# A vision tower on eight cores: the third norm by rows, its quantisation by halves, and a last projection whose weight pieces are turned by DMA

### What is the reference?

```python
h = h + attention(layernorm(h))                    # 32 heads, causal
h = h + low_rank_ffn(layernorm(h))                 # 1024 -> 256 -> 2 x 2752 -> 256 -> 1024
h = h + (layernorm(h) @ weight.T + bias)           # 1024 x 1024, the "last projection", wl
h = h + mx_ffn(layernorm(h))

def _layernorm(x, axis=-1, eps=1e-05):
    m = jnp.mean(x, axis=axis, keepdims=True)
    v = jnp.var(x, axis=axis, keepdims=True)
    return (x - m) / jnp.sqrt(v + eps)

def mx_qdq(x, s_bits=3, e_bits=4, group=32):       # along the last axis
    amax = max(abs(x)) of each group of 32
    scale = exp2(floor(log2(amax)) - 7)            # a power of two
    q = round x / scale to 4 exponent and 3 mantissa bits
    return q * scale

g = mx_qdq(x) @ mx_qdq(w_gate).T                   # 2752 x 1024
u = mx_qdq(x) @ mx_qdq(w_up).T
out = mx_qdq(silu(g) * u) @ mx_qdq(w_down).T       # 1024 x 2752
```

### What does the change do?

The pieces of the last projection are now turned by DMA transposes, as those of the attention stage are, so no weight piece is left for TensorE behind the last projection. The second block's step takes two pieces and the last block's step none. The third norm's sums are no longer broadcast over the partitions: three products with one column each (`row_sums`) give the sums per row, the first six blocks' ahead of the last block's, and the reciprocal root is worked out on tiles of 128x3 (`row_norm`). `hT` itself is turned to rows without its mean taken off; ScalarE takes the mean off as it reads PSUM. The reciprocal root goes into the group maxima and the inverse scales. The quantisation runs over the lower and the upper 512 channels of both sequences one after the other, with GpSimd scaling the upper half, and the first two blocks' gate and up products are split in the same way. Declarations, semaphores and the unscaled form of the quantisation that the later layers keep are left out of the diff.

```diff
--- before
+++ after
@@ -133,7 +133,7 @@
         put(("ffn", f), 0 if f == NF // 2 else 1)
     put(("v2",), 0)
     for m in range(KD):
-        put(("wl", m), 1 if m else 2)
+        put(("wl", m), (2, 2, 1, 1, 1, 1, 1, 0)[m])
     put(("end",), PIECES + ROUND_LAG)
     return at
@@ -151,7 +151,12 @@
 def by_dma(p):
-    return POINTS["att", 0][0] <= p + ROUND_LAG < POINTS["att", GROUPS - 1][1]
+    return any(POINTS[point][0] <= p + ROUND_LAG < POINTS[point][1] for point in POINTS if point[0] in ("att", "wl"))
+def dma_before(p):
+    return max((q for q in range(p % 2, p, 2) if by_dma(q)), default=None)
 def pe_turns_before(p):
@@ -161,7 +166,7 @@
 def turns_most(point):
-    if point[0] == "att" or point[0] == "wl":
+    if point[0] == "att":
         return 0
     return PIECES if point == ("end",) else {"v": 2, "v2": 3}.get(point[0], 1)
@@ -368,10 +376,11 @@
     ca, at = view(work, at, [NB, NS])
     cb, at = view(work, at, [NB, NS])
-    pz = mem.region("pz", 2 * KR * T * 4)
+    pz = mem.region("pz", 2 * KR * T * 4 + 16)
     pT, at = view(pz, 0, [KR, T])
     zT, at = view(pz, at, [KR, T])
-    yqT, _ = view(pz, 0, [KD, T], BF16)
+    yq_by_sequence, _ = view(pz, 0, [KD, NB, L + 1], BF16)
+    yqT = yq_by_sequence.rearrange("p k b w -> p k (b w)")[:, :, 0:T]
     A, _ = view(pz, 0, [2, NB, NS])
     ln_by_sequence = mem.sb("ln_t", [P, 6, NB, L + 1])
@@ -416,6 +426,11 @@
     P1 = ps[:, 0:2].rearrange("p k (m h) -> p (k m) h", h=L)
     P2 = ps[:, 2:4].rearrange("p k (m h) -> p (k m) h", h=L)
+    row_before, row_h, row_sq = (ps[:, n, 0:2 * (NB + 1)] for n in (SUM, SQS, PVB))
+    y_scale_p = ps[:, QB, 0:NB * G32 + HG]
+    y_inverse_p = ps[:, QB, 128:128 + NB * G32 // 2].rearrange("p (b g) -> p b g", b=NB)
+    Y_BANKS = ((2, 3), (0, 1))
     def rows_bank(n):
         return Q_BANKS[n % 3] if n < 4 else G_BANKS[n % 2]
@@ -569,9 +590,10 @@
         def turn(p):
             w, f, m = piece_of(p)
-            assert f is None
+            n = (w + P - 1) // P
             sp.wait_ge(sem["q_done"], p + 1)
-            sp.dma_start_transpose(wgu[:, m], dq[:, p % 2]).then_inc(dma_turned[p % 2], 16)
+            sp.dma_start_transpose(wgu[:, m] if f is None else wd[:, f:f + n, P * m:P * m + P], dq[:, p % 2, 0:n * P])\
+                .then_inc(dma_turned[p % 2], 16)
         for p in range(XS):
             piece(p)
@@ -735,8 +757,10 @@
         for m in range(KD):
             add_block(3, m)
             steps("wl", m)
-        centre(3)
-        steps("end")
+        pool.wait_ge(sem["y_scales"], 1)
+        pool.wait_ge(sem["y_centred"], 4)
+        x = y_half(1)
+        pool.tensor_tensor(x, x, per_group_of(yin), ALU.mult).then_inc(sem["y_scaled"], 1)
         for f in range(NF):
             n = block_rows(f)
@@ -771,9 +795,9 @@
                     exponent_of(v, amax).then_inc(sem["q_max"], 1)
                     v.drain()
                 if old >= 0 and by_dma(old):
-                    if by_dma(old - 2):
-                        v.wait_ge(*turned(old - 2))
+                    if dma_before(old) is not None:
+                        v.wait_ge(*turned(dma_before(old)))
                     v.tensor_tensor(by_group(dq[:, old % 2, 0:n]), by_group(q8[:, old % 2, 0:n]),
                                     per_group(size_p[:, old % 3, 0:n // MG]), ALU.mult).then_inc(sem["q_done"], 1)
                 elif old >= 0:
@@ -1097,19 +1121,16 @@
                                    ALU.add, ALU.mult).then_inc(sem["unit_dve"], 1)
             steps("ffn", f)
         with_norm("v2", B2, 2)
-        with_norm("wl", BL, 3)
-        steps("end")
-        def mx_quant(*jobs, rstd=None):
+        for m in range(KD):
+            steps("wl", m)
+            residual("wl", m, BL)
+        def mx_quant(*jobs):
             for read, done, x, rows_, n, sc, xf, x8, xq in jobs:
                 group_max(v, x, sc[0:rows_, 0, 0:n])
             v.drain()
-            if rstd is not None:
-                for (read, done, x, rows_, n, sc, xf, x8, xq), factor in zip(jobs, rstd):
-                    v.tensor_scalar(sc[0:rows_, 0, 0:n], sc[0:rows_, 0, 0:n], factor, None, ALU.mult)
-                v.drain()
             for read, done, x, rows_, n, sc, xf, x8, xq in jobs:
                 exponent_of(v, sc[0:rows_, 0, 0:n])
             v.drain()
@@ -1133,26 +1149,103 @@
             for read, done, x, rows_, n, sc, xf, x8, xq in jobs:
                 v.tensor_tensor(by_group(xq), by_group(x8), per_group(sc[0:rows_, 1, 0:n]), ALU.mult).then_inc(sem[done], 1)
-        for p in range(2):
-            v.wait_ge(*turned(max(q for q in range(p, PIECES, 2) if by_dma(q))))
-        v.drain()
-        v.wait_ge(sem["r_turned"], 2)
-        v.tensor_copy(rcol[:], ps[:, SQS, 0:NB * P].rearrange("p (b l) -> p b l", b=NB)[:, :, 0])
-        v.drain()
-        v.wait_ge(sem["y_turned"], NB + 1)
-        mx_quant(*(("a_read", "y_quant", ps[:, 2 * b:2 * b + 2].rearrange("p a (g e) -> p (a g) e", e=MG), P, D // MG,
-                    qsc[:, b], xs[:, b], q8[:, b], dq[:, b]) for b in range(NB)),
-                 ("a_read", "y_quant", by_group(ps[0:KD, SUM, 0:P]), KD, HG, csc, cls_f[0:KD], cls_8[0:KD], cls_q[0:KD]),
-                 rstd=(rcol[:, 0:1], rcol[:, 1:2], r[0:KD, CLS:CLS + 1]))
+        def row_norm():
+            h, sq_, mean, minus, t, a, s = (row[:, n] for n in range(7))
+            v.memset(ysc, 0.0)
+            v.wait_ge(sem["row_before"], 1)
+            v.tensor_copy(row[:, 0:2].rearrange("p n b -> p (n b)"), row_before).then_inc(sem["row_copied"], 1)
+            v.drain()
+            v.wait_ge(sem["row_sums"], 1)
+            v.tensor_tensor(mean, h, row_h[:, 0:NB + 1], ALU.add)
+            v.drain()
+            v.tensor_scalar(minus, mean, -1.0, None, ALU.mult).then_inc(sem["row_mean"], 1)
+            v.tensor_tensor(t, mean, mean, ALU.mult)
+            v.wait_ge(sem["row_sums"], 2)
+            v.tensor_tensor(sq_, sq_, row_sq[:, 0:NB + 1], ALU.add)
+            v.drain()
+            v.scalar_tensor_tensor(a, t, EPS, sq_, ALU.subtract, ALU.subtract)
+            v.drain()
+            v.tensor_scalar(a, a, -EPS, 0.5, ALU.min, ALU.mult)
+            v.drain()
+            v.tensor_scalar(t.bitcast(I32), a.bitcast(I32), 1, None, ALU.logical_shift_right)
+            v.drain()
+            v.tensor_scalar(s.bitcast(I32), t.bitcast(I32), -1.0, float(RSQRT_GUESS), ALU.mult, ALU.add)
+            for c in (1.5, 1.25):
+                v.drain()
+                v.tensor_tensor(t, s, s, ALU.mult)
+                v.drain()
+                v.tensor_tensor(t, t, a, ALU.mult)
+                if c == 1.25:
+                    v.tensor_scalar(s, s, 1.5, None, ALU.mult)
+                    v.drain()
+                    v.scalar_tensor_tensor(t, t, 5.0 / 3, t, ALU.add, ALU.mult)
+                v.drain()
+                v.scalar_tensor_tensor(s, t, c, s, ALU.add, ALU.mult)
+            v.drain()
+            return s
+        def y_quantised(s):
+            amax, size, inverse = (ysc[:, n] for n in range(3))
+            both = NB * G32
+            rows_of = [x[:, 0:both].rearrange("p (b g) -> p b g", b=NB) for x in (amax, size, inverse)]
+            cls_of = [x[0:KD, both:both + HG] for x in (amax, size, inverse)]
+            scale_rows = y_scale_p[:, 0:both].rearrange("p (b g) -> p b g", b=NB)
+            low, high = slice(0, G32 // 2), slice(G32 // 2, G32)
+            each = s[:, 0:NB, None]
+            v.wait_ge(sem["y_centred"], 2)
+            group_max(v, y_half(0), rows_of[0][:, :, low])
+            v.wait_ge(sem["y_centred"], 4)
+            group_max(v, y_half(1), rows_of[0][:, :, high])
+            v.wait_ge(sem["y_centred"], 5)
+            group_max(v, by_group(cls_f[0:KD]), cls_of[0])
+            v.drain()
+            v.tensor_tensor(rows_of[0], rows_of[0], each.to_broadcast((P, NB, G32)), ALU.mult)
+            v.tensor_scalar(cls_of[0], cls_of[0], s[0:KD, NB:NB + 1], None, ALU.mult)
+            v.drain()
+            exponent_of(v, amax)
+            v.drain()
+            scale_of(v, amax, size)
+            scale_of(v, amax, y_scale_p)
+            v.drain()
+            inverse_of(v, size, inverse)
+            v.drain()
+            v.tensor_tensor(yin, rows_of[2][:, :, high], each.to_broadcast((P, NB, G32 // 2)), ALU.mult)\
+                .then_inc(sem["y_scales"], 1)
+            v.tensor_tensor(y_inverse_p, rows_of[2][:, :, low], each.to_broadcast((P, NB, G32 // 2)), ALU.mult)
+            v.tensor_scalar(cls_of[2], cls_of[2], s[0:KD, NB:NB + 1], None, ALU.mult)
+            v.drain()
+            x = y_half(0)
+            v.tensor_tensor(x, x, per_group_of(y_inverse_p), ALU.mult)
+            v.tensor_tensor(by_group(cls_f[0:KD]), by_group(cls_f[0:KD]), per_group(cls_of[2]), ALU.mult)
+            v.drain()
+            limited(v, q8[:, 0:NB, 0:512], xs[:, 0:NB, 0:512])
+            limited(v, cls_8[0:KD], cls_f[0:KD])
+            v.drain()
+            def dequantised(half, groups):
```

(130 more changed lines are left out.)

### What does the profiler show before the change?

One profiled execution on the slowest core, in us unless ns is written; L12 is line 12 of the kernel. 1 busy time (PEld: TensorE's weight loads), 2 busy tenths in 40 slices (PEclk: granted clock), 3 DMA queues, 4 the chain that ended last, 5 costly groups with the idle time before them and its releaser, 6 DMA issues.

```text
span 587.1 us, 10369 instructions; the slowest of 8 cores (578.8 to 587.1 us)
## 1 busy us (share of the span) xinstructions
PE 460.7 (78%) x3054; PEld 382.5 (65%) x3054; DVE 452.3 (77%) x842; ACT 182.4 (31%) x396; POOL 259.0 (44%) x342
## 2 busy tenths in 40 slices
PE   0156658988899999968998788897799447998877
PEld 0145546877788888856876666685577326787745
DVE  4988778999788888856898689999469977277841
ACT  3744320543233333331222433342210006222210
POOL 3755701666744444423694456655625840000000
PEclk9977986997788888865997899999789875899989
DMA  6500001477997778733782286776607000000001
GB/s 174 170 0 1 4 1 36 130 228 245 246 189 199 172 185 172 192 92 99 214 235 83 89 253 226 239 233 211 205 27 222 28 1 1 2 2 1 2 18 55
DMA packets 37685, 71.62 MB, mean 122 GB/s; under 512 B 19968, under 2 KB 21248, under 8 KB 37632
## 3 DMA queue, kind: packets, MB, share of 16 engines
q1 hardware_dynamic: 37632, 70.98, 42.4%
HBM read 65.72 MB, written 1.05 MB: 114 GB/s over the span
## 4 chain that ended last, share of the span: by engine, by line
PE 34%; DVE 25%; DVEq 12%; issue 10%; DMA 8%; POOL 5%; ACT 4%; SPq 0%; ACTq 0%; POOLq 0%
PE ps L1485 17%; DVEq L769 7%; DMA quant<-wgu 4%; DVE quant L285 4%; DVE quant L281 4%; PE ps L1781 4%; PE ps L1603 3%; PE ps L1627 2%; DMA quant<-wd 2%; POOL quant L680 2%; PE ps L1614 2%; PE ps L1465 1%; DVE quant L267 1%; DMA ring<-v 1%; POOL mx_weights L542 1%
## 5 line engine op out<-in xcount | busy, mean ns | idle before, releaser
L680 POOL TENSOR_TENSOR quant<-quant 128x1024 f32<-128x1024 f32 (+1 forms) x67 | 123.8, 1847 | 9.9
L1485 PE MATMUL ps<-yT_t,ring 128*128 128x257 f32 x416 | 110.2, 428 | 2.2 <-DVE hT_t L1027 2.2
L1485 PEld LDWEIGHTS ps<-yT_t,ring 128*128 128x128 f32 x416 | 88.7, 218 | 17.7 <-issue 3.1
L285 DVE TENSOR_REDUCE quant<-quant 128x32 f32<-128x1024 f32 (+1 forms) x67 | 78.6, 1173 | 3.6 <-DMA quant<-wgu 2.6
L272 POOL TENSOR_SCALAR quant<-quant 128x32 int32<-128x32 int32 (+1 forms) x67 | 22.3, 333 | 132.3 <-DVE quant L267 131.3
L1485 PE MATMUL ps<-mx_weights,ring 128*128 128x257 f32 x256 | 67.0, 420 | 1.9 <-DVE mx_weights L990 1.0
L1485 PE MATMUL ps<-pz,ring 128*128 128x257 f32 (+1 forms) x208 | 55.4, 408 | 12.4 <-DVE pz L1089 4.5
L784 DVE TENSOR_TENSOR mx_weights<-quant,ps 128x1024 bf16<-128x1024 fp8e4 (+2 forms) x59 | 60.1, 1030 | 4.7
L281 DVE TENSOR_SCALAR quant<-quant 128x1024 fp8e4<-128x1024 f32 (+3 forms) x81 | 61.7, 762 | 2.6 <-POOL quant L680 1.3
L1485 PEld LDWEIGHTS ps<-mx_weights,ring 128*128 128x128 f32 x256 | 52.8, 212 | 11.3 <-issue 2.8
L1485 PEld LDWEIGHTS ps<-pz,ring 128*128 128x128 f32 (+1 forms) x208 | 40.7, 202 | 23.9 <-issue 17.8
(11 more groups left out here) (249 smaller groups left out, 840.4 us busy)
## 6 DMA issues: line engine op xcount, KB each, us to landing
quant<-wgu SPq DMA_DIRECT2D x43, 512.0 KB, 3.9
quant<-wd SPq DMA_DIRECT2D x16, 512.0 KB, 4.6
ring<-v SPq DMA_DIRECT2D x12, 512.0 KB, 6.6
ring<-wv SPq DMA_DIRECT2D x8, 512.0 KB, 11.3
ring<-wq SPq DMA_DIRECT2D x8, 512.0 KB, 4.5
ring<-wk SPq DMA_DIRECT2D x8, 512.0 KB, 4.3
ring<-wo SPq DMA_DIRECT2D x8, 512.0 KB, 3.9
ring<-wl SPq DMA_DIRECT2D x8, 512.0 KB, 5.2
```

Of the source, the lines that this page charges most:

```text
L285: return v.tensor_reduce(amax, x, AX.X, ALU.max, apply_absolute_value=True)
L680: pool.tensor_tensor(x, x, per_group(inverse), ALU.mult).then_inc(sem["q_scaled"], 1)
L1485: last = pe.matmul(unit_bank(kind, m)[0:rows_, 0:T], lhs(k), rhs(k), start=k == ks[0], stop=k == ks[-1])
```

### How long did it take before?

| | before |
|---|---|
| median of 3 executions | 588.03 us (582.01 to 588.49) |
| the profiled execution | 588.6 us |
| its span, on the slowest core (core 2) | 587.1 us |
| spans of the eight cores | 578.8 to 587.1 us |
| busy: PE, PEld, DVE, ACT, POOL | 460.7, 382.5, 452.3, 182.4, 259.0 us |
| mean granted clock, die 0 and die 1 | 0.862 and 0.879 |

### Did it help?

The kernel needs nearly the same time, 0.36% more.

The changed kernel takes 589.05 us (median of 20 executions, 585.26 to 591.79) against 587.86 us before (20 executions, 582.01 to 589.89). The ratio is 1.0036 with a 95% interval of 1.0019 to 1.0052: 1 to 3 us slower, by a change that was forecast to gain six. (The ratios here leave out executions in which one die ran slower than the other at a lower clock.) The profiled execution's span is 589.3 us on core 3 (587.1 before, on core 2).

What follows compares the result with a forecast made beforehand. The prediction took one serial chain, 25.7 us from last residual to first gate product, mostly VectorE's, as the bound. First product at about 19 us, 5 us gained by the second block's end; 588 less 5 to 7 gave 581.8, range 576 to 587.

Steps and rivals of the forecast that it cites:

- The last projection's pace, set by VectorE and GpSimd, stays.: In the last projection, ahead of the gap: the pace was to stay as it was, with no gain or loss.
- The rival: Last projection: DMA transposes share the weights' queue, nine steps each wait 0.7 us longer, 589 us; no chance of its own.
- First product at about 19 us: Gap before the gate products: the first product starts about 19 us behind the last residual rather than 25.7.
- 2.6 for the arithmetic: Third norm's root on 128x3 instead of 257 columns: thirteen steps take about 3.3 us, 2.6 us less.
- 1.5 for a wait: Between norm and quantisation: the wait for the turned `y` falls away, about 1.5 us gained.
- 4 for the quantisation by halves: Quantisation: turn back starts after one 1.2 us dequantising, not both, and GpSimd does the last scaling; some 4 us gained.
- less 2.5: Third norm's sums: the first six blocks' wait for GpSimd's last addition, ahead of the last block's; about 2.5 us lost.
- It waits once more, near 1.5 us, at a low clock: Split gate and up products: TensorE waits again before turning the upper half back, near 1.5 us lost.
- gain of 5 us at the end of the second block: End of the second block's gate and up products: 5 us gained in all.
- 5 to 7: Whole kernel: 5 to 7 us taken off 588 us, giving 581.8 us.

Runs made afterwards that it cites:

- the early turn: The changed kernel with the upper half's turn back moved ahead of the lower half's products: 587.93 us, ratio 0.9986 to the kernel before the change.
- both edits: The changed kernel with the old order of pieces and the upper half's turn back ahead of the lower half's products: 583.77 us, ratio 0.9911 to the kernel before.

### Why was the prediction wrong?

The prediction was 581.8 us, a gain of about 6 out of one serial gap: 25.7 us between the last residual addition of the last projection and the first gate product. The kernel took 589.05 us against 587.86, a ratio of 1.0036. The gap did shrink, to 20.9 us; what it gave was paid back in the stretch ahead of it and the two behind it.

**The step that failed: "The last projection's pace, set by VectorE and GpSimd, stays."** It grew from 39.07 to 41.49 us, alike on every core. The order in which the weight pieces are worked on is the main cause of the loss: 2.2 us here and 1.9 more in the gap behind. The prediction had no term for the order. The change gives the second block's step two weight pieces and the last block's none, so that the last piece is done early. But it was not done earlier. The second residual came 3.2 us later, GpSimd, which adds it into the norm's sum before it scales the next piece, idled 7.4 us instead of 4.3, VectorE in its turn waited 3.2 us for that piece, and the last piece's scaling started 35.9 us into the stage instead of 34.7. Then two residuals stood behind that piece instead of one, 1.2 us. With the old order of pieces alone put back, the stage took 39.27 us, and the kernel 585.05 us, a ratio of 0.9935 to the kernel before: the order alone is worth 1.0%, and turns a gain into a loss. The rival, that the DMA transposes slow the stage by sharing the queue with the weights, fell with the same run, which keeps them, and with one that adds nothing but them to the kernel before: 39.27 us too, where the rival wanted 0.7 us more in each of nine steps. The prediction gave this rival a time of 589 us. That this is nearly what was measured is luck, as the cause is another.

**"First product at about 19 us": 20.9.** The prediction had the norm's sums over the first six blocks, made per row by TensorE, wait for GpSimd's last addition, and priced that at 2.5 us together with the row sums themselves. The piece order made the wait longer: with the last two residuals back to back those sums started 0.64 us behind the last residual, and with the old order 1.30 us ahead of it. That is the whole 1.94 us between 20.87 and the 18.93 us that the old order gave; 19 was right for a schedule that the change did not have, and even there by luck. The prediction's own terms give 5.6 us (2.6 for the arithmetic, 1.5 for a wait, 4 for the quantisation by halves, less 2.5), that is 20.1 and not 19. Quantising by halves gave 2.3 us and not 4: 1.2 up to the first hand-over to TensorE and 1.1 from there to the first product. Its premise was off, as the kernel before, too, let the turn back start after the first sequence's dequantising; what held it was ScalarE's copy of the last weight piece. Taking away the ten turns of weight pieces, which had no term in the prediction, gave 1.6 us, as a run with nothing but the DMA transposes shows. The wait for the turned `y` gave 1.2 us. So it was also not VectorE that carried most of the gap: behind the root, from 484.5 us on, the chain of the kernel before ran through TensorE's piece turns and ScalarE's copies.

**The norm on 128x3 tiles.** Its arithmetic takes 3.2 us (483.43 to 486.67 us) against 5.9, as forecast (3.3). Yet the root is ready 9.35 us behind the last residual, and was 9.00 us before: the sums took back 3.0 us, where 2.5 were forecast. With the old order of pieces they took back 1.1, and the root was ready at 7.40 us. Twelve products of 128x128 f32 weights with one column of data, of which nine stand in front of the mean, take TensorE 5.4 us with one transpose between them (477.96 to 483.32 us); their weight loads were busy for all of it. With the changed order the statistics per row gained nothing by being small; the gap shrank because the piece turns are gone (1.6 us), the quantisation no longer waits for the turned `y` (1.2) and it works by halves (2.3); together 5.1 us, less the 0.35 by which the root is later.

**"It waits once more, near 1.5 us, at a low clock": 2.8 us.** The split of the first two blocks' products put a turn (0.9 us on the chain) and the wait for ScalarE's copy (1.3 us) between two runs of 16 products: 2.1 us instead of 1.5. The rest is the clock. It was granted at 0.50, and so at 1.2 GHz, from 3 to 5 us before the last residual addition ended; on core 3 TensorE had been busy for 0.63 of the 4 us around the fall. It rose to 2.4 GHz during the first products on four cores and only behind the interruption on the other four; the second block's activation came 7.1 to 7.3 us behind the first product there and 9.3 to 9.5 here, 5.46 before. With the turn back moved ahead of the products it came at 5.04 us, for a first product 0.42 us later. The Trainium skill, "TensorE: Matmul & The Clock Gate", Part 1, says that the gate decides on a beat of its own that does not start with the kernel, so that the same stream of matmuls warms up at different points; the two groups of cores agree with that.

**Not in the sum at all: 1.6 us at the end.** From the second block's activation on nothing was changed, but the stretch grew from 80.78 to 82.36 us on average. It is the clock's low level (1.2 GHz) behind the wait for the last quantisation: 3.4 us long on seven of eight cores before, 6.8 to 10.2 us on seven of eight after, with the same 1.9 us gap in front of it. From core to core, in all six kernels, the stretch from the last activation to the last output addition goes with that length: 29.0 to 29.1 us with 3 to 4 us of it, 30.0 to 30.6 with 6 to 7, 31.3 to 31.8 with 10 (two cores that ran at a granted clock of 0.81 left out). What sets the length is open: moving the products by a few us changed it both ways (80.57 us to the end with the old order of pieces and the turn ahead of the products, 81.87 with the DMA transposes alone, 82.1 with the old order alone), and no run filled the gap to take it away.

**The sum.** The prediction's gain of 5 us at the end of the second block, less 2.4 (projection), 1.9 (later sums) and 1.1 (2.8 us lost behind the first product, where 6.7 gained ahead of it less 5 gained in all leaves 1.7), would have left a loss of 0.4; with 1.6 at the end it is 2.0, where the ratio gives 1 to 3 us. The last step of the prediction, from 5 us to "5 to 7", had no term behind it. With the order of pieces put back and the turn ahead of the products the kernel took 583.77 us, a ratio of 0.9911, so the gap can be shortened as was forecast, and with these two edits that is worth 5 us. The forecast priced it from the timeline of the gap and took the schedule around it as given, though the diff rewrote that as well.

### What carries over to other kernels?

Where two engines alternate on one chain, moving a unit of work from the last step to an early one need not take it off the end: ask who waits for the step that it makes longer, and what then stands behind the last unit. Work out the cost of a changed table of counts in a diff as you would for changed code. If the engine that seems to carry a gap works beside a chain of two others, look at which of the two ends last: here the piece turns did. When a product is split so that it can start early, let everything that the second half needs be under way before the first half is issued; here that was worth 3.2 us behind the first product and cost 0.4 in front of it.

### What did the runs show of the hardware?

A single-column f32 product is not small: the sums per row took TensorE about 0.43 us each at the low clock (1.28 us for three, 477.96 to 479.24). That is twice a f32 transpose of 128 columns beside them (0.22 us each, four from 483.18 to 484.07). The trace has two instructions, each with a 128x128 weight load, for every such product, and one for a transpose.

The granted clock has a third reading besides 0.50 and 1.00. In the run with the old order of pieces, cores 2 and 3 were granted 0.81 in the gate and up stage where core 0 had 1.00 (busy us and count of PE, PEld, DVE, ACT, POOL, then clock, DMA share, GB/s; core 2, then core 0 in the second fence):

```profile
520.00:550.00 30.00, 28.99 (x231) 24.38 (x229) 22.09 (x60) 8.09 (x18) 2.02 (x11) 0.81 0.00 1
```

```profile
520.00:550.00 30.00, 26.13 (x240) 22.32 (x239) 23.33 (x63) 7.71 (x17) 2.20 (x12) 1.00 0.00 1
```

From the second block's activation those two cores took 87.2 and 87.1 us to the end, the other six 80.4 to 83.7. In three other profiled executions (the early turn, both edits, the DMA transposes alone) cores 6 and 7 alone were granted 0.81 from 338 to 414 us. The Trainium skill, "TensorE: Matmul & The Clock Gate", Part 1, knows a limit of 13/16 that takes a whole die when three of its cores run dense products; here two cores of four had it and their neighbours did not, so the measurement differs in that.
